# Cross attention over context pairs: loads issued in the order in which their buffers come free

### Which function is being tuned?

```python
def cross_attn(x, context, Wq, Wk, Wv):
    Q = x @ Wq
    K, V = (context @ Wk, context @ Wv)
    energy = jnp.einsum('bqd,bkd->bqk', Q, K)
    Sk = energy.shape[-1]
    lengths = jnp.sum(energy[:, 0] != 0, axis=-1)
    kidx = jnp.arange(Sk)
    pad = kidx[None, None, :] >= lengths[:, None, None]
    energy = jnp.where(pad, NEG_INF, energy)
    score = jax.nn.softmax(energy / np.sqrt(DK), axis=-1)
    return jnp.einsum('bqk,bkd->bqd', score, V)
...
z = cross_attn(x, context, Wq2, Wk2, Wv2)
x = layer_norm(x + z, ln2_g, ln2_b)
```

### Which lines change?

The four loads of features and four of keys keep their waits, buffers and sizes. Only the order in which SyncE comes to them is another: before it was features 4, keys 4, features 5, keys 5, features 6, keys 6, features 7, keys 7.

```diff
             @block.sync
             def _(sp):
-                for n in range(SLOTS, PAIRS):
+                def features(n):
                     sp.wait_ge(e_ps, BANKS * (n - SLOTS + 1))
                     self.load_features(sp, l2, n)
+
+                def keys(n):
                     sp.wait_ge(o_ps, n - SLOTS + 1)
                     self.load_keys(sp, l2, n)
+
+                features(SLOTS)
+                features(SLOTS + 1)
+                features(SLOTS + 2)
+                keys(SLOTS)
+                features(SLOTS + 3)
+                keys(SLOTS + 1)
+                keys(SLOTS + 2)
+                keys(SLOTS + 3)
                 sp.wait_ge(o_ps, PAIRS - 1)
                 self.load_head_weights(sp, l2)
```

### What does the profiler show before the change?

One profiled execution on the slowest core, in us unless ns is written; L12 is line 12 of the kernel. 1 busy time (PEld: TensorE's weight loads), 2 busy tenths in 40 slices (PEclk: granted clock), 3 DMA queues, 4 the chain that ended last, 5 costly groups with the idle time before them and its releaser, 6 DMA issues. The chain is left out here.

```text
span 564.7 us, 10311 instructions; the slowest of 8 cores (556.4 to 564.7 us)
## 1 busy us (share of the span) xinstructions
PE 477.1 (84%) x4009; PEld 405.7 (72%) x4009; DVE 368.6 (65%) x902; ACT 258.4 (46%) x489; POOL 100.4 (18%) x132
## 2 busy tenths in 40 slices
PE   5989999995996796679886987849999987879885
PEld 4888889995894474349773886639999876657785
DVE  4377799964449785343584984837888475848346
ACT  3239778851222553231244951536656251535343
POOL 3051543400004000000312203034110223000010
PEclk9989999996999998789999998979999998979998
DMA  5043499999301189944021000277000343520000
GB/s 107 1 115 95 133 233 280 254 209 166 68 2 40 71 212 239 237 77 119 0 77 33 2 1 15 70 200 220 1 1 0 80 109 75 108 61 1 3 2 5
DMA packets 59887, 52.57 MB, mean 93 GB/s; under 512 B 8996, under 2 KB 53294, under 8 KB 59838
## 3 DMA queue, kind: packets, MB, share of 16 engines
q1 hardware_dynamic: 59306, 51.64, 38.2%
q10 hardware_dynamic: 532, 0.26, 0.2%
HBM read 47.04 MB, written 0.09 MB: 83 GB/s over the span
## 5 line engine op out<-in xcount | busy, mean ns | idle before, releaser
L115 PE MATMUL PS<-all_ident 128*128 128x128 f32 x722 | 96.0, 289 | 15.8 <-PEq L649 6.5
L115 PEld LDWEIGHTS PS<-all_ident 128*128 128x128 f32 x722 | 90.9, 203 | 17.9 <-issue 17.0
L887 DVE TENSOR_TENSOR l0f_hl<-l_P,l0f_hh 128x448 fp32r<-128x448 f32 x64 | 45.8, 763 | 7.0 <-ACT l0f_hh L830 6.4
L822 ACT ACTIVATE l_P<-PS,l_P 128x448 f32<-128x448 f32 x64 | 40.3, 641 | 13.1 <-PE PS L756 13.1
L2774 DVE TENSOR_REDUCE l3att_parts<-PS 112x1 f32<-112x500 f32 x48 | 30.3, 671 | 12.0 <-PE PS L2540 11.5
L1972 ACT CAST l2att_PT<-PS 125x512 fp32r<-125x512 f32 x42 | 21.9, 594 | 31.3 <-PE PS L1904 31.3
L830 ACT CAST l0f_hh<-l_P 128x448 fp32r<-128x448 f32 x64 | 34.6, 570 | 0.0
L2018 DVE TENSOR_TENSOR l2att_PT<-PS,l2att_PT 125x512 fp32r<-125x512 f32 x42 | 26.3, 680 | 10.5 <-ACT l2att_PT L1972 10.5
L2012 DVE TENSOR_REDUCE l2att_neg<-PS 128x1 f32<-128x1500 f32 x14 | 24.1, 1719 | 11.3 <-PE PS L1897 11.3
L1170 ACT ACTIVATE l_P<-l_P,l1c_small 128x500 f32<-128x500 f32 x24 | 16.8, 701 | 27.2 <-DVE l1c_small L1220 27.2
L1208 DVE TENSOR_SCALAR_CACHE_REDUCE l_P<-PS 128x500 f32<-128x500 f32 x24 | 15.8, 676 | 18.5 <-PE PS L1065 18.3
(11 more groups left out here) (599 smaller groups left out, 1196.4 us busy)
## 6 DMA issues: line engine op xcount, KB each, us to landing
all_stock<-in_ctxT SPq DMA_DIRECT2D x12, 750.0 KB, 8.5
l0f_w<-in_L_ffn_W SPq DMA_DIRECT2D x16, 256.0 KB, 3.9
all_stock<-in_L_ffn_w SPq DMA_DIRECT2D x16, 256.0 KB
l_spare<-in_ctx SPq DMA_DIRECT2D x6, 672.0 KB
l0f_GB<-l0f_gates SPq DMA_DIRECT2D x8, 448.0 KB, 7.4
l_cT<-in_ctxT SPq DMA_DIRECT2D x4, 750.0 KB, 7.2
l_W<-in_ctx SPq DMA_DIRECT2D x4, 672.0 KB
l_QC<-in_ctxT SPq DMA_DIRECT2D x2, 750.0 KB, 11.5
```

Source lines behind the costliest of these rows:

```text
L115: pe.matmul(self.PS[:, bank, 0:128], self.ident[:, :], self.ident[:, :], start=True, stop=True)
L822: act.activation(hf[i % RING], PS[:, c, 0:HALF_TOK], ACT.Gelu, bias=b1[:, e, c:c + 1]).then_inc(h_in, 1)
L887: v.tensor_tensor(hl[:, half, c, :], hf[i % RING], hh[:, half, c, :], ALU.subtract).then_inc(hl_in, 1)
```

### How long did it take before?

| | |
|---|---|
| time, median of 2 runs | 567.01 us (566.05 to 567.97) |
| the profiled execution's own time | 566.44 us |
| span of its slowest core (core 1) | 564.7 us |
| spans of the 8 cores | 556.4 to 564.7 us |
| mean granted TensorE clock, core 1 | 0.948 |
| TensorE (PE) busy | 477.1 us, 84% |
| VectorE (DVE) busy | 368.6 us, 65% |
| ScalarE (ACT) busy | 258.4 us, 46% |

### What happened to the run time?

New time over old: 0.9716, so faster.

The changed kernel takes 551.41 us (median of 11 runs, 548.86 to 553.07), the kernel before on the same chips 567.2 us (median of 10). The ratio is 0.9716, 95% interval 0.9683 to 0.9748: 2.8% faster, about 16 us.

The account below looks back on a forecast made before the run. Late feature loads were taken to bound core 1's cross attention from pair 5 on. Energies 7 15.2 us earlier plus 1.5 us made 16.7, less 1 us for keys: 567.0 - 15.7 = 551.3; predicted 551.5 us, between 548 and 557.

Parts of the forecast that it names:

- the two large terms of its sum: Cross attention on core 1: energies 7 start 15.2 us earlier, and their own twelve matmuls give some 1.5 us back.
- the small term that was taken off: 1 us subtracted from the gain for keys 6 and 7, whose issues block the queue and are needed 15 us sooner.
- What bounds the stretch: Core 1's cross attention from pair 5 on: TensorE's energies are bounded by feature loads, waiting 11.3 us together.
- A round of 7.08 us where no load is late: Energies, transposes and weighed sum take 7.08 us; three such rounds from 205.69 put energies 7 at 226.9 instead of 242.09.
- The slow matmuls ahead of energies 7: Energies of pairs 5 and 6, after idling, last 4.38 and 4.85 us against 2.69, costing 1.7 + 2.2 us.
- The slow matmuls from energies 7 on: Energies 7's own twelve matmuls, slow as well, give some 1.5 us back, estimated from pair 5's 1.7.
- Both halves of the change are needed: SyncE's queue: features 5 and 6 go before 199 us, features 7 behind keys 4 alone; two fewer loads behind keys 4.
- The 1 us taken off for late keys: Keys 6 and 7, with queue-blocking issues (10.71 us for pair 5's four), needed 15 us sooner: 1 us off the gain.
- the 16.7 us: Most that the change could win on the path, before 1 us was taken off for keys 6 and 7.
- The way to the other side: Key loads become the limit, weighed sums of pairs 5 to 7 wait instead: about 567 us; chance of within 2% 0.14.

### Why was the prediction right?

It forecast 551.5 us, with a chance of 0.84 for faster by over 2%; measured were 551.41 us and a ratio of 0.9716. The mechanism and the two large terms of its sum held; the small term that was taken off did not, and that the total fits to 0.1 us is luck.

**The main cause.** The cross attention of layer 1 was bound by late loads of features for pairs 5 to 7 (features, keys or energies 7 are those of pair 7, the last). They stood in one in-order list behind a wait for the first weighed sum, while the DMA queue was empty for some 10 us. Sending features 5 and 6 in that time, and features 7 ahead of keys 5 and 6, took every load off TensorE's path: from the first energies to the last weighed sum the 8 cores took 80.7 us before and 64.6 after on average, 16.1 us less, and the whole kernel got 15.8 us faster (567.2 to 551.4). Behind that stretch nothing changed. With these loads left out altogether it is 64.5 us, so none of their cost is left.

**What bounds the stretch: right.** The prediction named waits of 11.3 us for features on core 1. After the change there are none.

**A round of 7.08 us where no load is late: right.** It was read from one round before. Afterwards rounds 4 to 7 take 6.9 us each on the same core, as the next energies start 0.2 us before the weighed sum's last matmul is done, and energies 7, forecast 15.2 us earlier, start 15.65 us earlier, counted from the first energies (48.6 us instead of 64.3).

**The slow matmuls ahead of energies 7: right in the sum, wrong as a cost of their own.** The prediction took the start of energies 7 from the length of rounds, 15.2 us earlier, and said that this holds 11.3 us of waits and 3.9 of matmuls at a lower clock. That split suggests that a faster clock would have been worth 3.9 us. It would not: with dummy matmuls that kept the old kernel's TensorE at full clock through the waits, energies 5 and 6 lasted 2.7 us instead of 4.4 and 4.9, energies 7 started no earlier (64.5 us after the first energies on core 1, before 64.3), and the time stayed the same (ratio 0.9997, 0.9971 to 1.0023). The loads set the start of energies 7, and what was slow ahead of them was hidden. The clock fell to 0.60 in the window that held a wait of 4.92 us, and it recovers by itself when the waits go. The Trainium skill, in TensorE: Matmul & The Clock Gate, section HAM oscillation — how this bites in real kernels, describes the same pattern, waits for DMA that drop the clock for the work behind them; the trace agrees on the drop, and the run with the waits filled shows that here it had a price only behind the last wait.

**The slow matmuls from energies 7 on: right.** The prediction gave them 1.5 us, and core 1 takes 15.6 us from the start of energies 7 to the last weighed sum where it took 17.3, so 1.7 us. On the mean of the cores it is 1.8 us, and the same 1.8 us were won there in the old kernel with its TensorE kept at full clock.

**Both halves of the change are needed: right in kind, too small in size.** The prediction said that three loads come early and that the burst of loads, which starts once the first weighed sum is done, is two loads shorter. With the new order kept, but nothing sent before the first weighed sum, the kernel was only 1.0% faster (ratio 0.9903): features came in time, and the weighed sums waited 3.7 and 5.1 us for keys instead. With features 7 alone put back behind keys 6 the ratio was 0.9807 and the stretch 7.9 us longer. Both losses were larger than I expected in those runs. In the first, the landing of the last keys was as the average load of 6.8 us gives it, 71 us after the first energies; I had compared it with the end of the last sum instead of its start, and the sum was slow besides, 4.3 us instead of 2.6. In the second, features 7 behind three loads of keys came 32 to 35 us after the first of these were sent, where loads of 6.8 us would give 29.4; why, no run took apart.

**The 1 us taken off for late keys: wrong step.** It was argued that the keys' slow issues would now bind. No core waits for keys for more than 0.4 us after the change (core 7), and the stretch has reached its floor. The total came out right by luck. On core 1 the stretch got 17.3 us shorter, 0.6 more than the 16.7 us before the 1 us was taken off, but core 1 also reached it 2.2 us later in the profiled execution, in work ahead of it that the change doesn't touch, and another core, 7, was the slowest; the mean core won 16.1. The 1 us stood in for such differences and not for what it named.

**The way to the other side** was that keys become the new limit. This did not happen, but the run that held the loads back shows it to be real: there the keys were late, and most of the gain was gone.

**Why the order of issue decides.** The trace of the kernel before shows keys 4 going out at 198.99 us, right after the first weighed sum, and features 5 only behind them at 202.99, though their buffer had been free since the second energies ended near 186 (TensorE and SyncE on core 1):

```profile
183.53 2.73 PE L1065 MATMUL PS<-all_stock,l1c_QT 128*64 128x500 f32 x12
...
202.99 0.88 SPq L1318 DMA_DIRECT2D all_stock<-in_ctxT  x2
```

The Trainium skill states in DMA: Bandwidth & Descriptors, section Anatomy of one DMA — SWDGE (gpsimd) path, where it follows a load that GpSimd issues, that DMA engines themselves don't wait on semaphores and that each wait happens on the issuing sequencer. By that, one blocked wait holds all issues behind it. These loads are issued by SyncE, and their trace agrees: nothing went out between 180.59 and 198.99 us, and with features 5 and 6 ahead of that wait they were out by 195.61.

### What carries over to other kernels?

Where one engine issues all loads, write down when each buffer comes free and issue in that order; look in the windows for a stretch in which the queue moves nothing while a later wait names a DMA. Reckon a burst to its last load, and compare that landing with the start of the work that needs it, since an order that saves the first consumer can move the lateness to the last one. Don't price waits and the low clock that follows them separately while a later load still sets the start: take the start that the rounds would have without the wait, and price the low clock only behind the last one (here 1.8 us).

### What did the runs show of the hardware?

Loads of keys (rows of 512 bytes in memory, each its own piece) moved 205 to 206 GB/s on core 1 from 225 to 235 us at a DMA share of 1.15 to 1.17, and loads of features (rows of 6000 bytes) 294 GB/s at 0.83, with the same 1.5 MB each. For 1.54 MB these rates make 7.5 and 5.2 us, an estimate. How long each kind takes in the mixed burst stays open: with three loads of keys ahead of features 7 the release times fit 8.5 us against 5.1, but with only one load sent ahead the mean stretch was 67.6 us where these sizes give 70.3, and with none sent ahead the last keys landed as 6.8 us for every load gives it. Whether the length of the pieces alone does it, or also the cut of each load of keys into two uneven ones, no run took apart.

The cores of one execution differ widely once the burst binds: 71.3 to 78.1 us for the stretch with the loads held back, against 64.2 to 65.8 after the change. As the slowest core is what counts, late loads can cost more than their mean: with one load ahead core 1 took 74.3 us and the other seven at most 68.6, though 2.7 us of that had come about ahead of the burst, with a granted clock of 0.50 to 0.87. Such drops in the first rounds come without late loads too: after the change core 4 stood at 0.50 from 185 to 190 us, its second energies took 5.27 us, and its stretch is 65.2 us instead of 64.3.
